# A transformer layer on eight cores: order of the first loads, and where the last head outputs are loaded

### Which function is being tuned?

```python
xn = _layernorm(x)
out = x + attention(xn) + ffn(xn)

# attention: qkv = xn @ w_attn + b_attn; scores = q @ k.T / 128 + slope[h] * (key - query), causal
#            softmax(scores) @ v, then @ w_proj + b_proj
# ffn:
dots = jax.nn.softmax(xn @ centroids.T / TEMPERATURE, axis=-1)
hits = dots > THRESHOLD                      # 0.01
query_sel, cluster_sel = jnp.any(hits, axis=1), jnp.any(hits, axis=0)
row_sel = cluster_sel[assignments]
dense = xn @ weight.T + bias
out = jnp.where(query_sel[:, None] & row_sel[None, :], dense, 0)
```

### Which lines change?

In the first stage the identity matrix and the other constants are loaded after x quarters, the centroids after the eighth quarter, and the weights after more normalised quarters; the centroid work of TensorE and VectorE comes one or more tiles later. On the odd cores the eight parts of the stored head outputs are issued two by two behind loads of x. The moves of the transposes out of PSUM were and stay on VectorE.

```diff
         def sync_program(sp, r, b):
-            sp.dma_start(out=ident[:], in_=ident_in).then_inc(s_const, 16)
...
                 if n == 3:
+                    sp.dma_start(out=ident[:], in_=ident_in).then_inc(s_ident, 16)
+                if n == 7:
                     sp.dma_start(out=cstage[:], in_=cent_t).then_inc(s_cent, 16)
-                if n == 7:
+                if n == 11:
                     sp.dma_start(out=battn[:], in_=b_attn_t).then_inc(s_const, 16)
...
+            def part_o(q, last):
+                k1 = min(4 * q + 4, last)
+                sp.dma_start(out=b.ofm[:, 4 * q:k1, :],
+                             in_=ofm_st[4 * q:k1, :, 0:r.ow].rearrange("k p t -> p k t")).then_inc(s_of, 16)
...
                 load_x(0)
                 load_x(1)
-                load_o(NH - 1)
+                for c in range(r.na):
+                    sp.wait_ge(o_st[c], 16 * (NH - 1))
                 for n in range(2, r.nq * r.lead):
                     load_x(n)
+
+                    for q in range(2 * (n - 2), min(2 * (n - 1), 8)):
+                        part_o(q, NH - 1)
...
-            po.wait_ge(l_nrm, 2)
+            po.wait_ge(l_nrm, 6)
             load_w(0)
+            po.wait_ge(l_nrm, 14)
             load_w(1)
...
         def tensor_program(pe, r, b):
-            pe.wait_ge(c_bf, 1)
-            for kc in range(NKC):
-                ins = pe.matmul(g_ps[0][:, 0:NCL], ones[:], b.ccv[:, kc, 0:NCL],
-                                start=(kc == 0), stop=(kc == NKC - 1))
-            ins.then_inc(c_sum, 1)
-            pe.wait_ge(s_const, 16 * 8)
+            pe.wait_ge(s_ident, 16)
+
+            def centroid_sums():
+                pe.wait_ge(c_bf, 1)
+                for kc in range(NKC):
+                    ins = pe.matmul(g_ps[0][:, 0:NCL], ones[:], b.ccv[:, kc, 0:NCL],
+                                    start=(kc == 0), stop=(kc == NKC - 1))
+                ins.then_inc(c_sum, 1)
...
             for t in range(r.nt):
-                if t == 1:
+                if t == 3:
                     pe.wait_ge(c_rdy, 1)
-                if t > 0:
+                    own_scores(0)
+                    own_scores(1)
+                if t >= 3:
                     own_scores(t - 1)
...
-                    if q < 3 and sum(r.groups[done // 8]) <= t:
+                    if q != 2 and sum(r.groups[done // 8]) <= t:
                         first_job(done)
                         done += 1
+                if t == 1:
+                    centroid_sums()
...
-                dv.wait_ge(s_const, 16 * 8)
+                dv.wait_ge(s_const, 16 * 7)
...
-                if t == 1:
+                if t == 2:
                     centre()
...
-                if t == 0:
+                if t == 1:
                     dv.wait_ge(s_cent, 16)
                     dv.tensor_copy(b.ccv[:, :, 0:NCL], csv).then_inc(c_bf, 1)
```

More of the change, by code:

```diff
@@ L278, in build_program @@
         s_ps = [ps(f"s_ps{s}", [128, 512], F32) for s in range(2)]
+        s_ident = sem("s_ident")
         s_const = sem("s_const")
@@ L391, in load_o @@
                 for q in range(8):
-                    k1 = min(4 * q + 4, last)
-                    sp.dma_start(out=b.ofm[:, 4 * q:k1, :],
-                                 in_=ofm_st[4 * q:k1, :, 0:r.ow].rearrange("k p t -> p k t")).then_inc(s_of, 16)
+                    part_o(q, last)
             def load_x(n):
```

### What does the profiler show before the change?

The page is one execution under the profiler, slowest core; times in us unless marked ns, Lnnn a source line. Parts: engine busy times, 40 slices in busy tenths (PEclk is TensorE's granted clock), DMA queues, the critical chain, the costliest instruction groups (busy, mean ns, idle before and its releaser), DMA issues.

```text
span 3311.6 us, 61121 instructions; the slowest of 8 cores (3172.7 to 3311.6 us)
## 1 busy us (share of the span) xinstructions
PE 3218.8 (97%) x23203; PEld 1983.4 (60%) x23203; DVE 726.8 (22%) x1709; ACT 959.0 (29%) x1936; POOL 363.4 (11%) x692
## 2 busy tenths in 40 slices
PE   3799999999999999999999999999999999999999
PEld 3556666666666666666666666655666556666665
DVE  6821222222221222221212222010000011111111
ACT  3643434333332323232333232322333210000000
POOL 0010000011100000011000000000000112222221
PEclk8999999999999999999999999999999999999999
DMA  7765566666666565666656555323322668888876
GB/s 220 227 119 118 117 124 124 127 133 123 134 124 122 118 125 123 131 124 126 123 118 123 122 128 113 53 42 49 46 41 42 141 119 139 140 138 141 139 139 117
DMA packets 168979, 395.03 MB, mean 119 GB/s; under 512 B 19440, under 2 KB 47728, under 8 KB 162416
## 3 DMA queue, kind: packets, MB, share of 16 engines
q0 software_dynamic: 99072, 218.15, 42.8%
q1 hardware_dynamic: 69616, 172.87, 17.1%
HBM read 590.37 MB, written 18.68 MB: 184 GB/s over the span
## 4 chain that ended last, share of the span: by engine, by line
PE 94%; DMA 2%; SPq 1%; DVE 1%; issue 1%; ACT 1%; DVEq 0%; POOL 0%; ACTq 0%; POOLq 0%
PE g_ps L538 82%; PE o_ps L628 4%; PE s_ps L609 4%; PE c_ps L650 1%; PE mt_ps L551 1%; SPq L393 1%; DMA xres<-xoT 1%; ACT xc L1036 1%; PE t_ps L587 1%; DMA w_b<-w_all 0%; DMA xr<-x_ln 0%; DVE bnst L784 0%; PE mt_ps L637 0%; DMA tri<-tri_in 0%; DVE xn_lo L750 0%
## 5 line engine op out<-in xcount | busy, mean ns | idle before, releaser
L1066 ACT ACTIVATE eb<-s_ps,btab 128x128 bf16<-128x128 f32 (+2 forms) x1348 | 581.5, 464 | 1015.0 <-PE s_ps L609 913.2
L538 PE MATMUL g_ps<-xn_hi,w_a 128*128 128x384 bf16 x4992 | 854.1, 327 | 0.0
L538 PEld LDWEIGHTS g_ps<-xn_hi,w_a 128*128 128x128 bf16 x4992 | 480.1, 98 | 301.1 <-issue 3.8
L538 PE MATMUL g_ps<-xn_lo,w_b 128*128 128x384 bf16 (+1 forms) x3072 | 614.5, 344 | 2.8 <-DMA w_b<-w_all 2.7
L538 PE MATMUL g_ps<-xn_lo,w_a 128*128 128x384 bf16 (+1 forms) x3072 | 616.2, 344 | 0.0
L538 PE MATMUL g_ps<-xn_hi,w_b 128*128 128x384 bf16 x3200 | 556.1, 326 | 0.0
L538 PEld LDWEIGHTS g_ps<-xn_hi,w_b 128*128 128x128 bf16 x3200 | 303.9, 98 | 182.7 <-issue 1.0
L538 PEld LDWEIGHTS g_ps<-xn_lo,w_b 128*128 128x128 bf16 x3072 | 283.5, 98 | 205.8 <-issue 4.6
L538 PEld LDWEIGHTS g_ps<-xn_lo,w_a 128*128 128x128 bf16 x3072 | 284.0, 98 | 202.7 <-issue 2.5
L776 DVE COPY vb<-mt_ps 128x384 bf16<-128x384 bf16 (+1 forms) x160 | 59.4, 371 | 1330.9 <-PE mt_ps L551 1330.9
L538 PE MATMUL g_ps<-ofm,w_b 128*128 128x384 bf16 x1920 | 316.9, 326 | 0.0
(11 more groups left out here) (86 smaller groups left out, 1198.7 us busy)
## 6 DMA issues: line engine op xcount, KB each, us to landing
xr<-x_rows SPq DMA_DIRECT2D x192, 512.0 KB, 4.8
w_a<-w_all POOLq DMA_DIRECT2D x320, 256.0 KB, 6.5
w_b<-w_all POOLq DMA_DIRECT2D x320, 256.0 KB, 6.4
xc<-x_cent POOLq DMA_DIRECT2D x48, 1024.0 KB, 10.2
xh<-x_ln SPq DMA_DIRECT2D x48, 512.0 KB, 6.1
xres<-xoT SPq DMA_DIRECT2D x64, 192.0 KB, 5.2
outT<-fb SPq DMA_DIRECT2D x64, 192.0 KB, 4.0
xr<-x_ln SPq DMA_DIRECT2D x16, 512.0 KB, 6.1
```

The costliest lines, as they stand in the source:

```text
L538: ins = pe.matmul(g_ps[jb % 2][:, 0:128 * n], wring[t % 2][:, kc * 128:(kc + 1) * 128], src[:, kc, c0:c0 + 128 * n], start=(kc == 0), stop ...
L1066: ins = ac.activation(b.eb[m % 4][:, e0:e1], s_ps[m % 2][:, e0:e1], AF.Exp, bias=btab[a % 2][:, col:col + 1], scale=1.0)
```

### What were the times without the change?

| | before |
|---|---|
| three runs, us | 3313.0, 3853.31, 3813.18 |
| profiled execution, its own time | 3313.21 us |
| its span on the slowest core (core 3, odd) | 3311.6 us |
| spans of the even cores | 3172.7 to 3178.0 us |
| spans of the odd cores | 3308.2 to 3311.6 us |
| PE busy | 3218.8 us (97%) |
| DVE, ACT, POOL busy | 726.8, 959.0, 363.4 us |

### Faster or slower?

The kernel now needs 0.62% less time.

The changed kernel takes 3292.8 us, the kernel before 3313.01 us in the same session, each the median of all 22 executions; the ratio is 0.9938, with a 95% interval from 0.9931 to 0.9946. So it is about 20 us faster, which is 0.6% and within 2%.

What follows compares the result with a forecast made beforehand. TensorE was taken to bound the kernel on the odd cores, busy 97% of the span, so only its idle time could be won. The sum was 3313.2 - 12.0 - 7 = 3294 us, expected between 3283 and 3309.

Steps and rivals of the forecast that it cites:

- The first place: Attention of head 31: reads ahead of the third x load hold TensorE 12.0 us for a mask; all 12.0 us taken off.
- the 7 us of the second: Normalising stage: 7 us for idle VectorE time plus 1 us for an earlier first quarter, less 1 us for late constants.
- the four pairs: Head 31: the read cut into four pairs, each behind a load of x, makes the third x load short again.
- 7 of the 9.6 us: Normalising stage, 25 to 75 us: later centroids, constants and weights free transfers, winning 7 of VectorE's 9.6 us idle.
- no room from 100 us on: Normalising stage: VectorE's chain sets the pace, busy 22.59 of 25 us from 100 us on, leaving no room.
- the DMA engines full from 25 to 75 us: Normalising stage: the DMA engines are full while VectorE idles 9.6 us between 25 and 75 us.
- Its 16.0 us for x: Normalising stage: VectorE waits 16.0 us for x in all, 10.4 of them before the first quarter lands.
- only 5.6 us of waits for x: Normalising stage: the part of VectorE's 16.0 us of waits for x that comes after the first quarter lands.
- The 1 us that it allowed for an earlier first quarter: Normalising stage: a gain of 1 us because the first quarter of x lands earlier.
- The slow end of 3323 us: Slower case: third-tile constants hold back transposes and reads meet weight loads, giving back 12 and 10 us; still within 2%.
- 1 us for VectorE waiting for late constants at the third tile: Normalising stage: the moved centroid work may cost 1 us by waiting for the constants at the third tile.
- The fear that pairs of reads meet the weights: Head 31: pairs may delay weights a little, with no row showing TensorE held; in the slower case 12 us given back.

### Why was the prediction right in its sum, and where its steps missed?

The forecast was 3294 us against 3292.8 measured, faster but within 2%, as the sum of two places. The first place was right in its mechanism; that the 7 us of the second came out is in good part luck.

**Main cause: the reads of the stored head outputs, 12 to 13 of 20 us.** The kernel before issued eight reads of up to 768 KB ahead of the third load of x. SyncE was held by these issues for 27.3 us, VectorE waited 12.7 us for that x, and the mask behind it in VectorE's order (a multiplication of exponentials that TensorE's next attention product needs) kept TensorE idle for 10.6 us (core 7; 12.0 on the slowest core), just where TensorE bounds the kernel. Issued two by two behind loads of x, with all else as in the kernel before, they took 11.7 us off, and TensorE's wait fell to 0.9 us. The forecast named this chain and took 12.0 us for it.

**A term it left out: the clock behind the wait.** The forecast priced the place by the idle time alone. On core 7 the stretch shortened by 13.1 us, 10.6 of them idle time and 2.5 us in which TensorE, after standing still, ran with a granted clock down to 0.57. With only the reads changed, each of the four odd cores won 1.0 to 2.5 us more behind head 30 than its wait had shrunk. A wait that is removed gives back that tail too.

**That the third load's place is enough was never said, and isn't so.** The forecast counted on the four pairs. With the rest of the change in place and only the third x moved ahead of a single burst of eight reads, VectorE waited 20.0 us for the fourth x and TensorE 7.9 us for later masks; that kernel took 3302.6 us where the kernel before took 3314.8, a gain of 12.2 us and not 20. The Trainium skill, DMA: Bandwidth & Descriptors, Queues, rings and completion order, says that each DMA engine consumes a queue's descriptors in ring order. The trace agrees, with the x issued right behind eight reads reaching VectorE 16.7 us after its issue (core 7), where the median of such loads from issue to landing is 5.2 us over the kernel (core 3).

**The first stage: 7 us forecast, 6.2 to 6.4 measured on core 7, but for the most part by another way.** The forecast took 7 of the 9.6 us that VectorE idled between 25 and 75 us, because centroids, constants and weights would leave the DMA engines to x, and held that there was no room from 100 us on, VectorE being busy 22.6 of 25 us. This step failed for most of the sum. Over the first six tiles only 3.0 us were won on core 7: VectorE's waits for x fell from 18.9 to 14.8 us, and a new wait for the centroid sums took 1.5. The changed kernel led by 9.1 us at the fifth tile and by 3.0 at the sixth. Holding back the weights only moved a wait for x from earlier tiles to the sixth: with the weights loaded as early as before the last tile's statistics came no later (163.4 to 165.9 us against 163.2 to 165.2). With centroids and constants early too, the sixth tile came at 74.8 to 75.8 us, no sooner than in the kernel before (75.1 to 75.5), though the first tile's transposes no longer waited for the constants, so delaying these loads carries the lead of some 2 us there. The larger part came over the last ten tiles, where I had seen no room: they took 90.8 to 92.3 us on the odd cores instead of 93.7 to 96.7, VectorE waiting 2.1 to 3.2 us for transposes instead of 4.5 to 7.5. This stayed with all loads of the stage as before but the new order of TensorE's and VectorE's work, and 4 of the 6 us with it. So the reason was mostly the order of work. Which part of it shortens the waits for transposes (the first products behind the fourth quarter instead of the third, or the scores moved later) was not tried alone.

**Readings that the forecast had wrong.** It called the DMA engines full from 25 to 75 us, but their share was 1.02 only in the first half and 0.79 in the second. Its 16.0 us for x left out 2.8 us of waits for the last two of the ring's eight buffers. It took 7 us of idle time where, by its own reading, only 5.6 us of waits for x lay behind the first quarter. The 1 us that it allowed for an earlier first quarter fits: on the odd cores that wait changed by 0.3 us more to 2.2 us less, 1.0 less on average. The slow end of 3323 us is not what giving back 12 and 10 us from 3294 makes (3316); it takes a second place 10 us slower than in the kernel before.

**The cost terms.** The forecast allowed 1 us for VectorE waiting for late constants at the third tile. That wait didn't show; VectorE waited 1.5 us for TensorE's centroid sums there instead (core 7). The fear that pairs of reads meet the weights and hold TensorE is borne out in little: TensorE waited 1.1 us or less for masks in the traces with pairs, but 6.0 us on one core of the kernel with early weights, so the slack of the pairs is small. That the weight loads caused this wait is not shown.

### What carries over to other kernels?

Look at what stands behind a small load in the order of the engine that uses it, and at what stands ahead of it in the order of the engine that issues it: here a 192 KB load behind eight large reads stopped an engine two steps away, and to spread the reads was worth more than to reorder one load. Price a wait on TensorE by the same pair of events in both traces, so that the lowered clock behind it is counted. And where a stage is bound by one engine while its DMA engines are full too, time several tiles before you credit a delayed transfer: here holding back the weights gave a lead of 9.1 us that was mostly gone a tile later, and delaying centroids and constants kept some 2 us. Look also at the short waits between engines, even in stretches that look 90% busy.

### What did the runs show of the hardware that was not expected?

Issuing is not free when much is already under way: eight reads of up to 768 KB took SyncE 19.6 to 27.9 us to issue in one go, while two of them, spaced some 6 us apart, took 1.0 to 5.7 us in the changed kernel (8.0 us on one core of another run). What holds the issues back is not shown. The first DMA that SyncE issued cost 4.9 us for a 32 KB identity, and the first four quarters of x together 6.4 us where they came first and 2.4 us behind the identity (core 7). To put x first brought VectorE's start 2.3 us nearer on core 7 (15.46 instead of 17.78 us), but less on the whole: over the odd cores of all traces the first tile's statistics were aggregated at 21.4 to 23.9 us with x first (mean 22.5) and at 22.5 to 24.3 with the identity first (mean 23.7).
